# Weighting the values in runs of six key tiles, with value and transpose pieces interleaved, in a decoder layer

## The edit

The weighting is done twice in a step, for six tiles each: after t = 1 for tiles 6 to 11 of the element before, and after t = 7 for tiles 0 to 5 of this one. There are eight buffers of probabilities. Transposes (t = 0, 2, 4) and value projections (t = 1, 3, 5) take turns, each with one bank of psA, and the key projections stand at t = 6, 8 and 10. The matmul and the judgement of the bound are moved from t = 8 of one step to t = 0 of the next. Some buffers of the other stages are laid into the stack buffer, which makes room for the probabilities (that part of the diff is left out, as is a wait in the preparation of the ternary weights).

```diff
@@ -177,7 +173,7 @@
         stack = sb("stack", [128, 2, G * S2 + PAD], BF16)
         qs = sb("qs", [128, 2, G, GQ], BF16)
         vt = sb("vt", [KP, 2, KT, G, 32])
-        probs = sb("probs", [KP, 4, G * GQ])
+        probs = sb("probs", [KP, 8, G * GQ])
         mask_in = sb("mask_in", [128, S2], I32)
         m01 = sb("m01", [128, S2], BF16)
         mb = sb("mb", [128, S2], BF16)
...
@@ -327,7 +331,9 @@
         SOME_AT = 2
 
 
-        FLAG_AT = 8
+        FLAG_AT = 6
+
+        TURNED, VALUED, KEYED = {0: 0, 2: 1, 4: 2}, {1: 0, 3: 1, 5: 2}, {6: 0, 8: 1, 10: 2}
 
         block = es.enter_context(nc.Block())
 
@@ -529,7 +535,7 @@
             def step(s):
                 b = s.b
                 for t in range(KT):
-                    if s is FIRST and t == 5:
+                    if s is FIRST and t == 4:
                         std(4, NP // 2, NP)
                     if s is FIRST and t == 6:
                         queries_half(1)
@@ -542,23 +548,23 @@
                     if s.has(0):
 
                         act.wait_ge(sc_done, KT * b + t + 1)
-                        at_least(act, pv_done, KT * b + t - 3)
+                        at_least(act, pv_done, KT * b + t - 7)
                         nc.scalar.activation(
-                            probs[:, t % 4, :].rearrange("p (h n) -> p h n", h=2),
+                            probs[:, (KT * s.u + t) % 8, :].rearrange("p (h n) -> p h n", h=2),
                             psS[0:KP, 2 * (t % 2):2 * (t % 2) + 2, 0:G * GQ // 2], ACT.Exp).then_inc(exp_done, 1)
-                    if s.has(2) and t < NJ:
-                        j = t
+                    if s.has(2) and t in TURNED:
+                        j = TURNED[t]
 
                         act.wait_ge(tr_done, NJ * (b + 2) + j + 1)
                         at_least(act, vp_done, NJ * (b + 1))
-                        nc.scalar.copy(ctxT[:, s.u, j * JW:(j + 1) * JW], psA[:, j % 2, 0:JW]).then_inc(ctxT_ev, 1)
-                    elif s.has(2) and t < 2 * NJ:
-                        j = t - NJ
+                        nc.scalar.copy(ctxT[:, s.u, j * JW:(j + 1) * JW], psA[:, 0, 0:JW]).then_inc(ctxT_ev, 1)
+                    elif s.has(2) and t in KEYED:
+                        j = KEYED[t]
                         act.wait_ge(kp_done, NJ * (b + 2) + j + 1)
 
                         if j == 0:
                             at_least(act, k_st[s.par(1)], 16 * (s.half(1) + 1))
-                        nc.scalar.activation(khl[:, 0, j * JW:(j + 1) * JW], psA[:, (j + 1) % 2, 0:JW], ACT.Identity,
+                        nc.scalar.activation(khl[:, 0, j * JW:(j + 1) * JW], psA[:, j % 2, 0:JW], ACT.Identity,
                                              bias=bk_c[:, :]).then_inc(khi_ev, 1)
 
             run_steps(act, step)
@@ -696,41 +703,42 @@
             def piece(s, t):
 
                 b = s.b
-                j = t % NJ
-                if t < NJ and s.has(2):
+                if t in TURNED and s.has(2):
+                    j = TURNED[t]
 
                     if j == 0:
                         pe.wait_ge(ctx_ld[s.u], 32 * (s.half(2) + 1))
                         at_least(pe, klo_ev, NJ * (b + 2))
-                        at_least(pe, v_ev, NJ * (b + 1))
-                    if j == 2:
-                        pe.wait_ge(ctxT_ev, NJ * (b + 2) + 1)
+                    else:
+                        pe.wait_ge(ctxT_ev, NJ * (b + 2) + j)
                     for n in range(TPB):
-                        last = nc.tensor.transpose(psA[:, j % 2, n * KP:(n + 1) * KP], cin[:, s.u, TPB * j + n, :],
+                        last = nc.tensor.transpose(psA[:, 0, n * KP:(n + 1) * KP], cin[:, s.u, TPB * j + n, :],
                                                    ident[0:KP, 0:KP])
                     last.then_inc(tr_done, 1)
-                elif NJ <= t < 2 * NJ and s.has(2):
-
-                    pe.wait_ge(ctxT_ev, NJ * (b + 2) + min(j + 2, NJ))
+                elif t in VALUED and s.has(1):
+                    j = VALUED[t]
+
+                    if j == 0:
+                        at_least(pe, klo_ev, NJ * (b + 2))
+                        at_least(pe, v_ev, NJ * (b + 1))
+                    else:
+                        pe.wait_ge(v_ev, NJ * (b + 1) + j)
+                    for n in range(TPB):
+                        k0 = (TPB * j + n) * KP
+                        last = nc.tensor.matmul(psA[0:KP, 1, n * D:(n + 1) * D], ctxT[:, s.par(1), k0:k0 + KP],
+                                                wvT[:, :], start=True, stop=True)
+                    last.then_inc(vp_done, 1)
+                elif t in KEYED and s.has(2):
+                    j = KEYED[t]
+
+                    if j == 0:
+                        pe.wait_ge(ctxT_ev, NJ * (b + 3))
+                    if j == 1:
+                        at_least(pe, v_ev, NJ * (b + 2))
                     if j == 2:
                         pe.wait_ge(klo_ev, NJ * (b + 2) + 1)
-                    nc.tensor.matmul(psA[:, (j + 1) % 2, 0:JW], wkT[:, :], ctxT[:, s.u, j * JW:(j + 1) * JW],
+                    nc.tensor.matmul(psA[:, j % 2, 0:JW], wkT[:, :], ctxT[:, s.u, j * JW:(j + 1) * JW],
                                      start=True, stop=True).then_inc(kp_done, 1)
-                elif 2 * NJ <= t < 3 * NJ and s.has(1):
-
-                    if j < 2:
-                        if s.has(2):
-                            pe.wait_ge(klo_ev, NJ * (b + 2) + 2 + j)
-                        else:
-                            at_least(pe, klo_ev, NJ * (b + 2))
-                            at_least(pe, v_ev, NJ * (b + 1))
-                    else:
-                        pe.wait_ge(v_ev, NJ * (b + 1) + 1)
-                    for n in range(TPB):
-                        k0 = (TPB * j + n) * KP
-                        last = nc.tensor.matmul(psA[0:KP, j % 2, n * D:(n + 1) * D], ctxT[:, s.par(1), k0:k0 + KP],
-                                                wvT[:, :], start=True, stop=True)
-                    last.then_inc(vp_done, 1)
 
             def weigh(s, k, t):
 
@@ -743,14 +751,14 @@
                     for j in range(4):
                         g = 4 * a + j
                         last = nc.tensor.matmul(psV[32 * j:32 * j + 32, a * GQ:(a + 1) * GQ], vt[:, s.par(k), t, g, :],
-                                                probs[:, t % 4, g * GQ:(g + 1) * GQ],
+                                                probs[:, (KT * s.par(k) + t) % 8, g * GQ:(g + 1) * GQ],
                                                 start=(t == 0 and a == 0), stop=(t == KT - 1), skip_group_check=True)
                 last.then_inc(pv_done, 1)
 
-            def weigh_two(s, k, t):
-
-                weigh(s, k, t)
-                weigh(s, k, t + 1)
+            def weigh_run(s, k, t):
+
+                for n in range(6):
+                    weigh(s, k, t + n)
 
             def denominators(s):
 
@@ -772,6 +780,16 @@
                     last = nc.tensor.matmul(psM[0:TOK, 0:D], oT[:, a, :], woT[:, a, :], start=(a == 0), stop=(a == 1))
                 last.then_inc(y2_done, 1)
 
+            def bound(s):
+
+                pe.wait_ge(qk_ready, s.b + 2)
+                if s.has(0):
+                    pe.wait_ge(nmax_ready, s.b + 1)
+                if s in steps[3:5]:
+                    pe.wait_ge(tern_ev, steps.index(s) - 1)
+                nc.tensor.matmul(psM[0:1, 0:H], qk_max[:, :], head_cols[:, :], start=True,
+                                 stop=True).then_inc(bound_done, 1)
+
             def maxima(s):
 
 
@@ -782,7 +800,11 @@
                     pe.wait_ge(v_ev, NJ * (n + 1))
                     if s.has(2):
 
-                        pe.wait_ge(calm_ready, n + 2)
+                        pe.wait_ge(klo_ev, NJ * (n + 2))
+                    else:
+                        pe.wait_ge(rec_c, 2 * s.b)
+                    if s in WEIGHT_STEPS:
+                        pe.wait_ge(tern_ev, WEIGHT_STEPS.index(s) + 2)
                     pe.wait_ge(stack_ld[s.par(1)], 32 * (s.half(1) + 1))
                     pe.wait_ge(rep_done, G * (n + 1))
                     at_least(pe, exp_done, KT * n)
@@ -819,6 +841,8 @@
                                                     keys_of(s.u, g, t), qs[0:ROWS, s.u, g, :], start=True, stop=True)
                         last.then_inc(sc_done, 1)
                     piece(s, t)
+                    if t == 0 and s.has(1):
+                        bound(s)
                     if t == FLAG_AT and s.has(1):
 
                         pe.wait_ge(calm_ready, b + 2)
@@ -826,9 +850,9 @@
                     if t == KT - 1 and s.has(1):
                         maxima(s)
                     if t == 1 and s.has(-1):
-                        weigh_two(s, -1, KT - 2)
-                    elif t > 1 and t % 2 and s.has(0):
-                        weigh_two(s, 0, t - 3)
+                        weigh_run(s, -1, KT - 6)
+                    elif t > 1 and t % 6 == 1 and s.has(0):
```

(51 more changed lines are left out.)

## The program it belongs to

```python
def _L0_xattn_ref(query, key, value, mask, Wq, bq, Wk, bk, Wv, bv, Wo, bo):
    # H = 16 heads of D_K = 8; query (32, 56, 128), key = value = ctx (32, 1500, 128)
    Q = proj(query, Wq, bq)
    K = proj(key, Wk, bk)
    V = proj(value, Wv, bv)
    scores = jnp.einsum('bhqd,bhkd->bhqk', Q, K) / np.sqrt(D_K)
    m = mask[:, None, :, :]
    scores = jnp.where(m == 0, NEG, scores)
    attn = jax.nn.softmax(scores, axis=-1)
    x = jnp.einsum('bhqk,bhkd->bhqd', attn, V)
    x = x.transpose(0, 2, 1, 3).reshape(b, -1, D_MODEL)
    return x @ Wo.T + bo
...
x = x + _L0_attn_ref(_layernorm(x), ...)
x = x + _L0_xattn_ref(_layernorm(x), ctx_1024, ctx_1024, mask_BxSxS2_ik0, ...)
x = x + _L0_ffn_ref(_layernorm(x), ...)
```

## Where the time went without the edit

| | |
|---|---|
| median of 3 runs | 761.64 us (758.39 to 762.52) |
| profiled execution: time, span | 755.78 us, 753.7 us |
| granted TensorE clock, mean of the span | 0.973 |
| busy in the span: PE, PEld, DVE, ACT, POOL | 93%, 72%, 73%, 68%, 29% |
| 400 to 640 us: PE busy, granted clock, DMA share | 238.90 of 240.00 us, 1.00, 0.86 |
| one step on TensorE, scores of t = 0 to the next scores of t = 0 | 400.61 to 419.70 us |
| scores L818 / exponentials L546 | 3072 matmuls, 212.2 us / 384, 920 ns each |
| weighting L745 | 6144 matmul passes, 188.8 us |
| keys projected L717 / values projected L731 / transposes L709 | 102.3 / 105.7 / 59.0 us |
| evictions: keys high half L561 (ACT), low half L1268 (DVE), values L1279 (DVE) | 677, 730, 685 ns each |

### Profiler output for the unedited kernel

One profiled execution on the slowest core, in us unless ns is written; L12 is line 12 of the kernel. 1 busy time (PEld: TensorE's weight loads), 2 busy tenths in 40 slices (PEclk: granted clock), 3 DMA queues, 4 the chain that ended last, 5 costly groups with the idle time before them and its releaser, 6 DMA issues.

```text
span 753.7 us, 28515 instructions
## 1 busy us (share of the span) xinstructions
PE 700.8 (93%) x11278; PEld 544.7 (72%) x11279; DVE 551.5 (73%) x1204; ACT 515.7 (68%) x734; POOL 219.4 (29%) x278
## 2 busy tenths in 40 slices
PE   3786789999999999999999999999999999998777
PEld 1563477777777777777777778777777777786456
DVE  6777688877777777777777777777777777763653
ACT  1343457777777777777777777777777777767687
POOL 4111333333333333333333333333333333330000
PEclk9876899999999999999999999999999999999999
DMA  7202887788888888888888888888888888750001
GB/s 153 51 0 75 195 185 170 175 174 191 193 193 196 190 195 191 196 190 193 193 193 192 194 191 195 190 192 186 197 188 194 186 195 196 168 138 9 1 13 37
DMA packets 106725, 119.81 MB, mean 159 GB/s; under 512 B 31264, under 2 KB 84288, under 8 KB 106688
## 3 DMA queue, kind: packets, MB, share of 16 engines
q1 hardware_dynamic: 106688, 119.29, 70.6%
HBM read 90.11 MB, written 29.16 MB: 158 GB/s over the span
## 4 chain that ended last, share of the span: by engine, by line
PE 84%; DVE 6%; ACT 4%; issue 2%; DMA 2%; POOL 1%; SPq 0%; DVEq 0%; ACTq 0%; POOLq 0%
PE psS L818 22%; PE psV L745 22%; PE psA L731 11%; PE psA L717 11%; PE psA L709 6%; PE psM L845 2%; ACT hT L582 2%; PE psM L772 1%; PE psS L885 1%; PE psS L911 1%; PE psM L765 1%; DMA qhl_scratch<-qhl 1%; DMA bo_r<-in_L_xattn_bo_dram 1%; DVE qe L1238 1%; DVE stat L1331 1%
## 5 line engine op out<-in xcount | busy, mean ns | idle before, releaser
L546 ACT ACTIVATE probs<-psS 125x896 f32<-125x896 f32 x384 | 349.1, 920 | 163.3 <-PE psS L818 160.8
L467 POOL COPY stack<-mb 57x750 int32<-57x750 int32 x256 | 202.8, 847 | 396.6 <-DVE mb L1227 371.1
L818 PE MATMUL psS<-qs,stack 121*128 121x112 bf16 x3072 | 212.2, 214 | 5.4 <-ACT probs L546 2.6
L818 PEld LDWEIGHTS psS<-qs,stack 121*128 121x128 bf16 x3072 | 167.5, 98 | 41.3 <-issue 33.1
L745 PE MATMUL psV<-probs,vt 125*32 125x112 f32 x6144 | 188.8, 263 | 1.4 <-issue 1.2
L745 PEld LDWEIGHTS psV<-probs,vt 125*32 125x32 f32 x6144 | 141.7, 110 | 61.5 <-issue 38.5
L731 PE MATMUL psA<-wvT,ctxT 128*125 128x128 f32 x768 | 105.7, 280 | 1.1 <-DVE vt L1279 0.5
L717 PE MATMUL psA<-ctxT,wkT 128*128 128x500 f32 x192 | 102.3, 616 | 3.8 <-DVE khl L1268 3.4
L731 PEld LDWEIGHTS psA<-wvT,ctxT 128*125 128x125 f32 x768 | 91.5, 188 | 2.5 <-DVE khl L1268 1.4
L1215 DVE TENSOR_SCALAR_CACHE_REDUCE m<-mask_in 57x1500 bf16<-57x1500 int32 x32 | 54.8, 1712 | 39.8 <-issue 39.7
L1279 DVE COPY vt<-psA 125x512 f32<-125x512 f32 x96 | 63.2, 685 | 16.4 <-PE psA L731 15.8
(11 more groups left out here) (196 smaller groups left out, 550.1 us busy)
## 6 DMA issues: line engine op xcount, KB each, us to landing
stack<-khl_scratch SPq DMA_DIRECT2D x64, 750.0 KB, 9.7
khl_scratch<-khl SPq DMA_DIRECT2D x32, 750.0 KB, 3.7
cin<-in_ctx_dram SPq DMA_DIRECT2D x32, 672.0 KB
mask_in<-in_mask_BxSxS_ik_dram SPq DMA_DIRECT2D x32, 281.2 KB
qhl_scratch<-qhl SPq DMA_DIRECT2D x32, 112.0 KB, 7.1
qs<-qhl_scratch SPq DMA_DIRECT2D x64, 56.0 KB, 2.0
cin<-in_ctx_dram SPq DMA_DIRECT2D x32, 78.0 KB
mask_in<-in_mask_BxSxS_ik_dram SPq DMA_DIRECT2D x32, 46.9 KB
```

The costliest lines, as they stand in the source:

```text
L467: nc.gpsimd.tensor_copy(stack[CROW:ROWS, s.par(1), g * S2:(g + 1) * S2].bitcast(I32), mb[CROW:ROWS, :].bitcast(I32)).then_inc(rep_done, 1)
L546: nc.scalar.activation(probs[:, t % 4, :].rearrange("p (h n) -> p h n", h=2), psS[0:KP, 2 * (t % 2):2 * (t % 2) + 2, 0:G * GQ // 2], ACT.E ...
L818: last = nc.tensor.matmul(psS[:, 2 * (t % 2) + g // 4, (g % 4) * GQ:(g % 4 + 1) * GQ], keys_of(s.u, g, t), qs[0:ROWS, s.u, g, :], start=Tr ...
```

## On the chip

The kernel now needs 13.9% more time.

The changed kernel takes 864.74 us (863.65 to 867.78, 4 runs) against 760.01 us of the kernel before in the same runs: 1.139 times as long, 95% interval 1.133 to 1.145. It was forecast to become slower, but at 824 us, and not above 852.

What follows compares the result with a forecast made beforehand. TensorE's almost gapless list was taken to set the 19.1 us step; 3.4 us of new waits less 1.1 us of saved turns was given as plus 2.2 us, over about 28 steps plus 62 us: 824 us, range 785 to 852.

Steps and rivals of the forecast that it cites:

- turns between weighting and other work: On TensorE, a turn there and back costs about 0.27 us; four fewer in each step give back 1.1 us.
- The four waits it named: TensorE's new waits: scores about 0.5 us, transpose about 1, bound 0.7 to 1, third value piece some 1.2.
- the change adds waits only: On TensorE, all arithmetic is kept; per step only 3.4 us of waits and 1.1 us of saved turns are counted.
- The count of 28 even steps: Over the whole kernel, plus 2.2 us a step over about 28 full steps gives plus 62 us.
- The forecast's 3.4 us less 1.1: In each step, 3.4 us of waits together less 1.1 us of saved turns, given as plus 2.2 us.
- The slack of VectorE and ScalarE from 400 to 640 us: In the 19.1 us step of the kernel before, ScalarE and VectorE were said to have some 3 us of slack.
- The way to the other side: VectorE and ScalarE run early enough, waits below 0.3 us a step, about 0.8 us kept: 738 us; chance of faster 0.1.

## Review

### Why the prediction had the direction right and the size wrong

**The main cause.** The kernel before had TensorE busy in 238.9 of 240 us of its steady part, so what TensorE has to wait for is added to the time. The change took about 0.9 us of turns a step from TensorE and put its pieces behind serial rows of work of VectorE and ScalarE. The trace after has 102.8 us of waits of TensorE with five names: the copies of the value pieces 31.9 us, the bound's wait for VectorE's largest keys 23.1, the load of the queries 20.1, the exponentials 14.9, the low half of the last keys 12.8. Over 26 steady steps the step grew from 18.97 to 22.17 us: 2.4 us of the 3.2 are such waits less the turns saved, 0.8 are a lower TensorE clock at every second boundary between steps. Both halves of the change slow the kernel alone: with pairs instead of runs of six it still took 828.2 us, with the runs of six alone in the old order 841.3 us, against 761.3 us before and 864.7 us with both.

**The order.** Before, the first three pieces of a step were transposes, which ScalarE evicts, while VectorE did the mask, the sums and the queries. The change puts value pieces there, with one bank, which VectorE has to empty between its own jobs. That VectorE's row sets the step was shown for the new order with pairs: cutting VectorE's work on the mask, with TensorE's matmuls as they were, made that kernel 22.7 us faster (828.2 to 805.5 us) and the kernel before no faster at all (ratio 1.0006). Moving the bound's matmul out of the way there gave nothing (832.5 us), because its wait was taken over by the next matmul that needs VectorE, the one of the mask (31.4 us of waits instead of 5.1). With runs of six the same row starts later, when the run ends (VectorE stood idle for 0.83 us before the sums); the cut of the mask was not tried there, nor were two banks for the value pieces in the new order.

**The runs of six.** With the runs alone, in the old order, TensorE waited 42.0 us for exponentials and 39.3 us (21.0 and 18.3) for the keys' low half. ScalarE stood dry for 4.53 us around a run and had four exponentials of 0.9 us in a row behind it. This is read from the trace of that run; a faster ScalarE or more score banks were not tried.

**The prediction step by step.**

- That turns between weighting and other work cost TensorE time: right. The weight loads pause for 0.17 us at a turn in the trace before. The forecast gave 1.1 us a step; measured, a run of six takes 2.44 us where three pairs took 2.70, and two entries of about 0.1 us fall away, so (0.26 + 0.2) x 2 = 0.9 us. The Trainium skill, page "TensorEngine Tiling (Array Packing)", section "Key Properties", says that changing the tiling mode drains TensorE. The trace agrees: the pause of 0.17 us stands where the 32-column matmuls end and others follow.
- The four waits it named, at the scores, the transposes, the bound and the third value piece: right in place and nearly in size. In a step in which the clock stays whole the scores wait 0.36 us (forecast 0.5), the transposes 0.74 (1), the bound 0.71 (0.7 to 1), the third value piece 1.14 (1.2). From start to start the four cost 3.6 us, where their listed idle times are 2.95; less 0.9 us such a step is 21.6 us, 2.7 us above the mean of 18.97 us before, where 2.2 was forecast.
- That the change adds waits only, with TensorE's own work as fast as before: this is the step that failed. The sum had no term for the clock. In 13 of 26 steps the granted clock fell to 0.50 for 2 us or more behind the boundary, and the value piece and the run behind it took 5.08 instead of 3.47 us in a typical pair. That is 1.6 us in 13 steps, about 21 us. With the bound's matmul moved behind the first value piece the clock was 1.00 from 200 to 640 us and the kernel took 837.0 us, 27.7 us less than the changed kernel; of the 26.1 us between the two profiled spans (862.3 and 836.2 us) 22.5 are TensorE's busy time (716.6 to 694.1 us) and only 3.6 its idle time. Why the clock falls at every second boundary stays open.
- The load of the queries, which TensorE now waits for, was not followed in the prediction. It cost little in the steady steps: with a wait of 1.26 us for it a boundary took 7.57 us from the last scores to the end of the run, as much as without one. The reason is that the first three waits are one chain, from the projection of the last keys over both evictions and the largest keys to the bound, 4.52 us with the load's wait (299.11 to 303.63) and without (432.44 to 436.96). An earlier wait only takes the place of a later one.
- The count of 28 even steps, with nothing for the start and the end, failed too. The first four full steps grew by 17.4 us (78.1 to 95.5), about twice the rate of the forecast, with a granted clock of 0.93 from 100 to 200 us where it was 1.00 before. The stretch ahead of them grew by 5.4 us, with one wait of 9.4 us for the load of the queries, and the end by 2.7. In sum: 62.3 us of waits less turns in 26 steps, 20.8 of clock, 17.4 and 8.1 are the 108.6 us of span, against 62 us. That the first of these equals the whole forecast is luck, 26 steps at 2.4 us for 28 at 2.2.
- Two slips changed little. The forecast's 3.4 us less 1.1 are 2.3 us a step and not 2.2, which gives 826 us. The slack of VectorE and ScalarE from 400 to 640 us was not some 3 us a step but 4.4 and 4.8 (idle for 55.8 and 61.0 of the 240 us, 12.7 steps).
- The way to the other side, that the waits would shrink below 0.3 us a step: wrong. The slack was there only as an average over the step. At the boundary VectorE's sums, first value copy, queries and second value copy stood in a row without a break (441.10 to 446.30 us).

### What to carry to other kernels

Before work of a saturated engine is regrouped, write down for each of its pieces which engine empties it and what that engine does just before: the slack of an evicting engine counts at that place, not as an average over the step. Keep pieces that one engine evicts apart from that engine's own serial work, and spread long stretches that release nothing to the others. When a wait is removed and the time stays, look for the row of work that it was a part of; cutting work from that row, with a control in the kernel before, tells more than moving the wait. Compare idle and busy time apart: a wait that was moved here gave most of its gain as busy time, through the clock.

### What the runs showed of the hardware

The granted clock can fall at boundaries whose single waits are below a microsecond. In the changed kernel, at a boundary with waits of 0.89 and 0.77 us, TensorE was busy for 2.21 of the 4 us from 410 to 414 us at a granted clock of 1.00. The clock was then 0.50 in each half microsecond from 414.5 to 417.5 us and 1.00 again from 418 us. The value piece in between took 1.97 us instead of 1.10. The Trainium skill, page "TensorE: Matmul & The Clock Gate", Part 1, "The HAM clock gate", gives 1.2 and 2.4 GHz as the two levels. The trace agrees, with 0.50 and 1.00 in these windows. The same part of the Trainium skill says that activity releases the throttle. The trace agrees: TensorE worked through the value piece and the run of six without a pause while the clock was low, and the clock rose within the run.

It is not each such wait that does it. At the next boundary TensorE was busy for 2.19 of 4 us (433 to 437 us) and the clock stayed at 1.00. With the bound's matmul moved behind the value piece, waits of 1.57 and 1.41 us stood in one step, and the clock stayed at 1.00 from 200 to 640 us. Which pattern of work lowers it was not settled.
